# Attention: one early exponential-table load, hinted loop jumps, spread loads and two row-maximum buffers

**Profiler page.** The page is one execution under the profiler, slowest core; times in us unless marked ns, Lnnn a source line. Parts: engine busy times, 40 slices in busy tenths (PEclk is TensorE's granted clock), DMA queues, the critical chain, the costliest instruction groups (busy, mean ns, idle before and its releaser), DMA issues. The chain is left out here.

```text
span 7084.2 us, 155107 instructions
## 1 busy us (share of the span) xinstructions
PE 6690.1 (94%) x52946; PEld 2673.3 (38%) x52948; DVE 5992.2 (85%) x6571; ACT 4645.0 (66%) x8518; POOL 186.1 (3%) x132
## 2 busy tenths in 40 slices
PE   6998659999999999999999999999999999998899
PEld 5444313333333333333333333333333333335444
DVE  5666759988999999989999989898999999974655
ACT  1001208877888888878888878787888888883000
POOL 0001310000000000000000000000000000001000
PEclk9998859998999999989999989998999999998899
DMA  3224720101010101010101010101011010004311
GB/s 122 78 71 135 225 39 9 23 5 19 9 24 4 25 4 25 4 24 4 24 4 25 3 24 4 24 4 24 4 24 18 10 24 3 3 4 137 117 53 50
DMA packets 147808, 254.04 MB, mean 36 GB/s; under 512 B 63936, under 2 KB 89424, under 8 KB 143824
## 3 DMA queue, kind: packets, MB, share of 16 engines
q1 hardware_dynamic: 147152, 245.00, 14.6%
HBM read 142.18 MB, written 102.76 MB: 35 GB/s over the span
## 5 line engine op out<-in xcount | busy, mean ns | idle before, releaser
L1084 DVE TENSOR_REDUCE at_mx<-at_m 128x1 f32<-128x1024 f32 x4096 | 4991.5, 1223 | 432.4 <-PE at_m L959 392.8
L1056 ACT ACTIVATE at_ex<-at_s 128x512 f32<-128x512 f32 x8192 | 4445.0, 595 | 1005.4 <-PE at_s L980 491.1
L959 PE MATMUL at_m<-at_k,at_q 48*128 48x512 f32 x8192 | 3101.4, 462 | 90.3 <-DVE at_mx L1084 49.9
L980 PE MATMUL at_s<-at_q,at_k 50*128 50x512 f32 x8192 | 3101.5, 457 | 32.7 <-ACT at_ex L1056 32.7
L990 PE MATMUL at_po<-at_ex,at_v 128*32 128x256 f32 x32816 | 2720.2, 404 | 81.9 <-POOL at_v L928 49.8
L959 PEld LDWEIGHTS at_m<-at_k,at_q 48*128 48x128 f32 x8192 | 1254.2, 193 | 1882.3 <-DVE at_mx L1084 1591.3
L980 PEld LDWEIGHTS at_s<-at_q,at_k 50*128 50x128 f32 x8192 | 1253.4, 190 | 93.3 <-ACT at_ex L1056 90.7
L990 PEld LDWEIGHTS at_po<-at_ex,at_v 128*32 128x32 f32 x32816 | 657.1, 109 | 1625.2 <-issue 884.7
L496 PE MATMUL f1e_ps<-f_we,f1e_xt 128*128 128x512 f32 x1024 | 445.2, 595 | 12.8 <-DMA f1e_xt<-normalised 12.8
L496 PE MATMUL f2e_ps<-f_we,f2e_xt 128*128 128x512 f32 x1024 | 441.6, 594 | 12.7 <-DMA f2e_xt<-normalised 12.7
L496 PEld LDWEIGHTS f2e_ps<-f_we,f2e_xt 128*128 128x128 f32 x1024 | 195.3, 191 | 259.1 <-issue 251.9
(11 more groups left out here) (142 smaller groups left out, 1523.0 us busy)
## 6 DMA issues: line engine op xcount, KB each, us to landing
at_q<-q_parts SPq DMA_DIRECT2D x96, 256.0 KB, 14.5
at_k<-k_parts SPq DMA_DIRECT2D x96, 256.0 KB, 16.7
q_parts<-ap_part SPq DMA_DIRECT2D x64, 256.0 KB, 2.7
k_parts<-ap_part SPq DMA_DIRECT2D x64, 256.0 KB, 3.0
attended<-at_o SPq DMA_DIRECT2D x256, 34.0 KB
f1n_x<-in_x SPq DMA_DIRECT2D x16, 512.0 KB, 3.9
normalised<-f1n_n_xt SPq DMA_DIRECT2D x16, 512.0 KB, 2.7
f1e_xt<-normalised SPq DMA_DIRECT2D x16, 512.0 KB, 4.4
```

The lines of the kernel that those rows point to most:

```text
L959: ins = pe.matmul(pm[w][:, h * QB:(h + 1) * QB], Q[p][rows, base + i * P:base + (i + 1) * P], K[p][rows, c * CW + h * QB:c * CW + (h + 1) ...
L980: pe.matmul(ps[event(t) % NS][:, :], K[p][rows, j * P:(j + 1) * P], Q[p][rows, sb_ * QU + g * QB:sb_ * QU + (g + 1) * QB], start=True, sto ...
L1056: ac.activation(Ex[QUAD * (j % NX) + 2 * g + 1 - half][:, :], ps[event(t) % NS][:, :], ACT.Exp)\
L1084: ve.tensor_reduce(out=mx[:, i, c:c + 1], in_=pm[w][:, :], op=ALU.max, axis=AX.X)\
```

**Starting point.**

| what | value |
|---|---|
| median of the timed runs | 7113.21 us |
| profiled execution, its own time | 7085.96 us |
| its span | 7084.2 us |
| PE, DVE, ACT busy in the span | 94%, 85%, 66% |
| row-maximum reductions (L1084) | 4096, 4991.5 us, 1223 ns each |
| exponentials (L1056) | 8192, 4445.0 us, 595 ns each |
| DVE idle before L1084, released by TensorE (L959), 1060 to 6430 us | 319.2 us |
| DVE idle before L1084, released by the negated maximum (L1106), same stretch | 22.2 us in 62 waits |
| first query load of a pair issued (SyncE), four in a row | 2073.26, 2427.99, 2750.91, 3101.07 us |

**Task.**

```python
q = _apply_rope(proj(Wq, bq), cos, sin) * HEAD_DIM ** (-0.5)
k = _apply_rope(proj(Wk, bk), cos, sin)
attn = jax.nn.softmax(jnp.einsum('bhsd,bhtd->bhst', q, k), axis=-1)
out = jnp.einsum('bhst,bhtd->bhsd', attn, proj(Wv, bv))
```

**Change tried.** ScalarE executes one exponential on a small tile ahead of its loops. The outer loops and the inner ones of ScalarE and VectorE are made with a hint on the back edge. The queries and keys of the next pair are loaded in six portions of one query and one key transfer, in the first three units of a pair. VectorE's loop holds two units, which write two maximum buffers in turn; a unit's maxima are negated after the first reduction of the next unit.

```diff
@@ -42,6 +42,11 @@
 
     eng.wait_ge(sem, value)
     eng.sem_inc(tick, 1)
+
+
+def loop(nc, eng, first, end):
+
+    return nc.Fori(first, end, engines=bass.OrderedEngineSet([eng.engine]), hint_back_edge=True)
 
 
 class Chain:
@@ -793,6 +798,7 @@
     W = 32
     CH = 3
     BL = 32
+    LOAD_AT, LOAD_GAP = 4, 8
     assert EVENTS % NS == 0 and KT % NX == 0 and STEPS == KT and SB == 4 and PB == 8
     with ExitStack() as ctx:
         def sb(n, shape, dt=F32):
@@ -807,7 +813,8 @@
         V = [sb(f"v{p}", [P, 2, KT, W]) for p in range(NB)]
         Ex = [sb(f"ex{j}", [P, QB]) for j in range(NX * QUAD)]
         O = sb("o", [P, QB])
-        mx = sb("mx", [P, TQ, CQ])
+        mx = [sb(f"mx{u}", [P, TQ, CQ]) for u in range(2)]
+        warm, warmed = sb("warm", [P, 1]), sb("warmed", [P, 1])
         nm = sb("nm", [P, TQ])
         m2 = sb("m2", [P, 2 * TQ], F32R)
         m2T = sb("m2T", [P, 2 * TQ])
@@ -829,6 +836,7 @@
         s_row = sem("rowout")
         s_mq = sem("mq")
         s_out = sem("out")
+        s_warm = sem("warm")
         s_tick = sem("tick")
         LOADS = 2 * 2 * len(TERMS)
 
@@ -839,14 +847,15 @@
         def event(t):
             return t if t < COPY_AT else t + 1
 
-        def load(sp, p, k):
-
+        def load_term(sp, p, k, w, t):
+
+            rows = slice(HALF * w + HD * t, HALF * w + HD * (t + 1))
+            for dst, src in ((Q[p][rows, :], q_parts[TERMS[t][0]]), (K[p][rows, :], k_parts[TERMS[t][1]])):
+                sp.dma_start(dst.bitcast(F32), src[:, bass.ds(head(k, w), 1), :].rearrange("r h s -> r (h s)"))\
+                  .then_inc(s_ld[p], DMA)
+
+        def load_values(sp, p, k):
             for w in range(2):
-                for t, (a, b) in enumerate(TERMS):
-                    rows = slice(HALF * w + HD * t, HALF * w + HD * (t + 1))
-                    for dst, src in ((Q[p][rows, :], q_parts[a]), (K[p][rows, :], k_parts[b])):
-                        sp.dma_start(dst.bitcast(F32), src[:, bass.ds(head(k, w), 1), :].rearrange("r h s -> r (h s)"))\
-                          .then_inc(s_ld[p], DMA)
                 sp.dma_start(vst[p][:, w, :, :],
                              v_in[:, bass.ds(head(k, w), 1), :].rearrange("p h n -> p (h n)")
                              .rearrange("p (k d) -> p k d", d=HD)).then_inc(s_lv[p], DMA)
@@ -857,7 +866,7 @@
 
             full = (NPAIR - 2) // NB
             assert full * NB == NPAIR - 2
-            with eng.Fori(0, full) as n:
+            with loop(nc, eng, 0, full) as n:
                 for r in range(NB):
                     step(r, n * NB + r, n, True)
             step(0, NPAIR - 2, full, True)
@@ -867,7 +876,10 @@
             @block.sync
             def _(sp):
                 hold(sp, s_one, 2, s_tick)
-                load(sp, 0, 0)
+                for w in range(2):
+                    for t in range(len(TERMS)):
+                        load_term(sp, 0, 0, w, t)
+                load_values(sp, 0, 0)
 
                 def rows_of_max(p, sb_, v):
 
@@ -889,13 +901,16 @@
                 hold(sp, s_one, 4, s_tick)
 
                 def step(r, k, n, more):
-                    if more:
-
-                        hold(sp, s_s, k * (SB * TILES) + 1, s_tick)
-                        hold(sp, s_vh, k + 1, s_tick)
-                        load(sp, 1 - r, k + 1)
                     for sb_ in range(SB):
                         u = k * SB + sb_
+                        if more and sb_ < len(TERMS):
+
+                            for w in range(2):
+                                hold(sp, s_s, k * (SB * TILES) + (sb_ * TILES + (LOAD_AT + w * LOAD_GAP) * QUAD + 1), s_tick)
+                                load_term(sp, 1 - r, k + 1, w, sb_)
+                            if sb_ == 0:
+                                hold(sp, s_vh, k + 1, s_tick)
+                                load_values(sp, 1 - r, k + 1)
                         if sb_ < SB - 1:
                             rows_of_max(r, sb_ + 1, u + 1)
                         elif more:
@@ -1039,6 +1054,8 @@
             @block.scalar
             def _(ac):
                 ac.sem_inc(s_e, E0)
+                ac.wait_ge(s_warm, 1)
+                ac.activation(warmed[:, :], warm[:, :], ACT.Exp)
 
                 def take_output(u):
 
@@ -1059,7 +1076,7 @@
                             take_output(u)
 
                 def step(r, k, n, more):
-                    with ac.Fori(0, SB) as sb_:
+                    with loop(nc, ac, 0, SB) as sb_:
                         unit(k * SB + sb_)
 
                 pairs(ac, step)
@@ -1073,20 +1090,26 @@
                 ve.sem_inc(s_out, 2 * QUAD * DMA)
                 ve.sem_inc(s_row, 2 * DMA)
                 ve.sem_inc(s_m2, 1)
-                ve.memset(nm[:, :], 0.0).then_inc(s_ch, 1)
-
-                def find_max(k, v):
+                ve.memset(warm[:, :], 0.0).then_inc(s_warm, 1)
+                ve.memset(mx[1][:, :, :], 0.0).then_inc(s_ch, 1)
+
+                def find_max(k, v, u):
                     m, w = k // 2, k % 2
-                    if k == 0:
-                        ve.wait_ge(s_ch, v * CH + 1)
                     ve.wait_ge(s_m, v * RED + (k + 1))
                     i, c = w * TI + m // CQ, m % CQ
-                    ve.tensor_reduce(out=mx[:, i, c:c + 1], in_=pm[w][:, :], op=ALU.max, axis=AX.X)\
+                    ve.tensor_reduce(out=mx[u][:, i, c:c + 1], in_=pm[w][:, :], op=ALU.max, axis=AX.X)\
                       .then_inc(s_mr, 1)
 
+                def negated(v, u):
+
+                    ve.wait_ge(s_ch, v * CH + 1)
+                    ve.wait_ge(s_mr, v * RED + 2)
+                    ve.tensor_reduce(out=nm[:, :], in_=mx[u][:, :, :], op=ALU.max, axis=AX.X, negate=True)\
+                      .then_inc(s_ch, 1)
+
                 def split(n, v):
 
-                    ve.wait_ge(s_ch, v * CH + (n + 1))
+                    ve.wait_ge(s_ch, v * CH + (n + 2))
                     high, low = m2[:, 0:TQ], m2[:, TQ:2 * TQ]
                     if n == 0:
                         ve.wait_ge(s_m2, v + 1)
@@ -1097,17 +1120,18 @@
                         ve.wait_ge(s_row, v * DMA + DMA)
                         ve.transpose(m2T[:, :], m2[:, :].bitcast(F32)).then_inc(s_m2, 1)
 
-                def unit(v):
+                def unit(v, u):
                     for k in range(RED):
-                        find_max(k, v)
-                        if k < CH:
-                            split(k, v)
-                    ve.wait_ge(s_mr, v * RED + (RED + 2))
-                    ve.tensor_reduce(out=nm[:, :], in_=mx[:, :, :], op=ALU.max, axis=AX.X, negate=True)\
-                      .then_inc(s_ch, 1)
-
-                with ve.Fori(0, NPAIR * SB) as v:
-                    unit(v)
+                        find_max(k, v, u)
+                        if k == 0:
+                            negated(v, 1 - u)
+                        elif k <= CH:
+                            split(k - 1, v)
+
+                with loop(nc, ve, 0, NPAIR * SB // 2) as it:
+                    for u in range(2):
+                        unit(it * 2 + u, u)
+                negated(NPAIR * SB, 1)
                 for n in range(CH):
                     split(n, NPAIR * SB)
```

**Effect.** New time over old: 0.9615, so faster.

The changed kernel takes 6840.78 us (median of 4 runs, 6809.25 to 6845.1) against 7103.76 us before (4 runs in all): a ratio of 0.9615, 95% interval 0.957 to 0.966, or 263 us less. The profiled execution took 6809.25 us, with a span of 6807.5 us; it is the fastest of the four.

What follows compares the result with a forecast made beforehand. VectorE's reductions bound attention at full clock; hint minus 170 to 220 us, table loads 35, second buffer 20, spread loads 10 to 20, less 20 to 40 for remaining stalls: about minus 260, 6850 us, 8 in 10 between 6780 and 6960.

Steps and rivals of the forecast that it cites:

- The sum: Whole kernel: all terms together give about minus 260 us, so 6850 us; chance of faster by over 1% is 0.93.
- VectorE as the bound at full clock: Attention phase: row-maximum reductions fill 19.91 of 20 us on VectorE and sum to 4991.5 of 5373 us.
- The mechanism: Attention phase: after a short stall TensorE gets a low clock and VectorE waits; one such stall costs 6 to 11 us.
- Jumps that have to fetch code: Loop jumps in attention: the hint takes most of the stalls and cold stretches, minus 170 to 220 us.
- The spread loads: Next pair's query and key loads in attention, issued in portions instead of one burst: minus 10 to 20 us.
- The table load: ScalarE, each unit of a round's first pair: without the load about 1 us saved in 32 units, minus 35 us.
- The second buffer: VectorE's wait for the negated maximum, 22 us in all: the second maximum buffer brings minus 20 us.
- The rival that did not come: VectorE's two-unit loop stalls at 32 jumps, 10 us each, hint useless, loads disturb TensorE: 7300 us; slower by over 1%: 0.02.

**Why the prediction was right, and where its terms were not.**

**The main cause.** The change takes away nearly all the stretches in which TensorE ran at its lower clock. A window of 10 us is called cold where the granted clock is under 0.97 of full speed. Before, attention had 28 stretches of cold windows, all but the one at the phase's start behind a stop of TensorE of 1.0 to 3.3 us, and VectorE stood idle for 250 us in them, the stops included; after, there are 2 stretches, with 11 us. What VectorE lost in the other windows fell from 110 to 58 us. The profiled times of all kernels run follow these two sums:

| kernel, profiled execution | us | cold windows of 10 us | DVE not busy in them, us | in the others, us | us less both |
|---|---|---|---|---|---|
| changed | 6809 | 3 | 11 | 58 | 6740 |
| changed, two copies more at each pair's start | 6868 | 22 | 82 | 45 | 6741 |
| changed, two copies more in each unit | 6908 | 29 | 98 | 68 | 6742 |
| changed, table loaded in the units | 6917 | 30 | 116 | 61 | 6740 |
| before, hint on ScalarE's inner loop | 6977 | 39 | 158 | 95 | 6724 |
| changed, loads bunched | 7002 | 56 | 213 | 47 | 6742 |
| changed, no hints | 7012 | 63 | 236 | 48 | 6728 |
| before | 7086 | 70 | 250 | 110 | 6726 |

The last column stays within 18 us while the time goes over 277 us, and most of the differences are in the column of the cold windows. A profiled execution is one of several: the changed kernel's was its fastest, those with the loads bunched and without hints were the slowest of theirs. Where the grid of windows begins moves a row by a few windows and a few us.

Where the clock fell says what each part of the change was worth. A burst is the 14 loads for the next pair, issued together at a pair's start; an outer jump ends a round of two pairs, and an inner jump on ScalarE leads from one unit of a pair to the next; the second pair is that of a round. VectorE's idle, from 6 us ahead of each fall to the rise, was in the kernel before:

| place | stretches before | DVE idle, us | stretches after |
|---|---|---|---|
| 17 to 32 us behind the first load of a pair's burst | 10 | 104 | 0 |
| inner jumps of second pairs, on ScalarE | 11 of 21 jumps | 93 | 0 |
| outer jump, with the table load behind it | 6 of 6 jumps | 60 | 1 |
| the phase's start; a second pair's start | 1; 0 | 4; 0 | 0; 1 |

One stop of TensorE behind a burst in the kernel before, and the windows:

```profile
2096.47 1.08 PE L990 MATMUL at_po<-at_ex,at_v 128*32 128x256 f32 x8 [3.34 <-issue]
```

```profile
2090.00:2100.00 10.00, 6.66 (x52) 2.51 (x52) 5.60 (x5) 4.68 (x9) 0.00 (x0) 0.75 1.13 129
2100.00:2110.00 10.00, 10.00 (x60) 3.15 (x58) 5.36 (x5) 5.22 (x10) 1.04 (x1) 0.50 0.23 33
2110.00:2120.00 10.00, 10.00 (x68) 3.26 (x60) 5.85 (x6) 4.96 (x10) 0.00 (x0) 0.55 0.01 2
```

**The sum: right.** Forecast was about minus 260 us, 6850 us; measured were 6841 us, minus 263. The terms of the forecast add up to minus 195 to 275 us, 235 at their middles. VectorE as the bound at full clock holds: the 4096 reductions are as long as before and attention came 283 us nearer to their sum. The mechanism holds as well: a short stall, then a low clock, and VectorE waits. How the sum was divided does not.

**Jumps that have to fetch code: right in kind, too large in size.** The hints on the loops' jumps were to bring 170 to 220 us. With the hints alone taken from the changed kernel it took 109 us more (6950 us); the hint given alone to ScalarE's inner loop in the old kernel brought 92 us (7015 against 7108 us), as much as the 93 us of idle at its inner jumps. The forecast took each stall to cost 6 to 11 us; 10 of the 21 inner jumps did not cool the clock. That these idles are code fetches shows in the instruction queue q14: 209 packets before, 210 with the hints away, 98 with the hint on ScalarE's inner loop alone, 69 in the changed kernel. Before, a second pair took most of them, a first pair few (the DMA view from 2428 to 2751 us, a first pair, then from 2751 to 3101 us, a second pair: packets, MB, share):

```profile
q14 instruction: 5, 0.04, 0.1%
...
q14 instruction: 22, 0.18, 0.2%
```

The Trainium skill ("Runtime: NRT & Kernel Launch", section "Instruction fetch mechanics") says that a taken branch to code outside the two pages that an engine holds has to fetch before it goes on. The traces agree that such jumps fetch and idle some 2 us; why the first pair's loop, which has the same body but for a table load, did not, no run here settles.

**The spread loads: the term that was most mis-sized.** The forecast gave them 10 to 20 us, and counted the low clock behind a burst with the stall at the outer jump, so that it went to the hints. But the bursts come at every pair's start but the last, and in the kernel before 10 of them stopped TensorE for 1.4 to 3.3 us without a wait and cooled the clock, with 104 us of VectorE's idle. With the loads alone bunched again the changed kernel took 6995 us, 154 us more; a burst kept TensorE without instructions for up to 3.90 us, and the clock then was 0.50 to 0.70 for 30 us. Not all of the 154 us is that: 8 of 18 stretches were behind a burst, with about 103 us of idle, and 10 began at a pair's start before its first load was issued. So the term is about 100 us by either kernel. The step that failed is the division: the low clock behind the bursts was laid to the jumps.

**The table load: right inside a unit, not separated at the jump.** The forecast was 35 us, about 1 us in 32 units. The trace before has 28 loads, not 32: the last first pair, outside the loop, has none. In an undisturbed unit the load costs 0.88 us (79.88 against 79.00 us), 25 us for 28. Without the early exponential the kernel took 96 us more. At the outer jump the load stands behind 2.5 to 2.7 us of idle, and the clock fell there 6 times of 6, with 58 us of VectorE's idle. But it also fell at 6 pair starts without a load, with 54 us, where ScalarE's idle grew from about 1.1 us to 1.9 us and more when the code moved by a few instructions. And with two copies added in each unit instead, and no table load, it fell at all the outer jumps too. So what the load itself adds at the jump is not shown. The Trainium skill ("ScalarE: Activation LUTs", section "What ACT_TABLE_LOAD costs") has 1283 ns for the load, and the traces agree with 1.28 us; the idle ahead of the load at the jump is not a part of it, since the changed kernel has 2.45 us there with no load.

**The second buffer: about right.** With a table load in both, a unit went from 80.17 us in the old kernel to 79.88 us; with none in either, from 79.20 to 79.00 us. Times 64 units that is 13 to 19 us, and 20 were forecast. It was not run alone.

**Why the terms do not add.** The three larger parts, each put back alone, cost 109, 154 and 96 us, 359 together, where the whole change brought 263. At a pair's start the jump, the table load and the burst come within some 40 us of each other, and with any one of them back the clock falls there again, at stalls too that had left it alone in the changed kernel. So the right sum rests on terms that were off in both directions: the hints were given what the bursts cost. That is partly luck.

**The rival that did not come.** VectorE's loop with two units in its body was to stall at its 32 jumps, and the kernel to end at 7300 us. In the changed kernel VectorE has 14 idles over 1.2 us in the phase, 13 of them behind a ScalarE idle at a pair's start and one behind a ScalarE idle 19 us into the last pair, and none at its own loop.

**What stays open.** A stall's length alone does not say whether the clock falls. In the changed kernel TensorE idled 1.53 us at one pair's start and kept 1.00, and 1.03 us at another and fell. With two copies added inside the units, which cooled nothing themselves, ScalarE's idle at the 7 starts of second pairs grew from 0.9 to 1.2 us to 2.5 to 2.8 us, and at the 6 outer jumps it stayed at 2.5 to 2.7 us; the clock fell at 12 of the 13, and at the outer jumps of the changed kernel, with the same idle, at one of 6. How code position sets these idles was not tried. That the changed kernel has only 2 cold stretches may therefore depend in part on where its code happens to lie.

**What to carry to other kernels.**

Where an engine has little slack at full clock, price a short stall by what the granted clock does in the windows behind it: here stops of TensorE of 1.0 to 3.3 us took 17 us of lower clock along on average (459 us in the 28 stretches of the kernel before), and some stops of the same length took none. Look for all the stalls of a place together, and sort the cold stretches of the trace by what stands ahead of them before dividing a forecast among the parts of a change. And price a burst of loads by the instruction fetches it delays, not only by its own data.

**What was not expected of the hardware.**

A hint on the outer loop, whose round is two pairs long, did not take ScalarE's idle at its jump away: 2.45 to 2.68 us at all six. On TensorE it did: that engine's own idle there, 2.7 to 3.2 us before, is gone, and only a wait of 1.5 to 1.8 us for ScalarE is left. Where ScalarE's inner loop has the hint, a new idle stands at the start of the second pair, 0.9 to 1.2 us in the changed kernel and 1.55 to 1.85 us with the hint alone; the two kernels without that hint have none there. Two instructions more in ScalarE's loop body made it idle 2.59 us at the second pair's start where it had idled 1.18 us. And a full DMA queue stopped TensorE for 3.90 us although the profile shows nothing else that it waited for: its instructions came late.
